# One fused GNN, attention and expert kernel: scores with the operands exchanged, rows ahead of the norm in V, two row turns and three weight chunks moved

## The chip, the cores and the metric

The kernel runs on one core of one Trainium2 chip. The metric is device microseconds of one execution, the median of several runs. Smaller is better.

## The reference

The input has 1250 rows of 1024 values; all is float32.

```python
xn = layernorm(x)
x = x + gnn(xn, edges, edge_weight, ...) + mix(xn, ...)
x = x + ffn(layernorm(x), router_w, ...)
```

The three parts, cut to what the change and the prediction speak of:

```python
# gnn: 21250 edges
h = sigmoid(x @ wenc.T + benc);  h2 = h @ conv_weight
agg = segment_sum(h2[src] * edge_weight[:, None], dst)
p = (agg + h @ lin_weight.T) @ wdec.T + bdec
# mix: 16 heads of 64
Q, K, V = ln(x @ Wq + bq), ln(x @ Wk + bk), ln(x @ Wv + bv)
phi_Q, phi_K = tanh(Q @ Wfq + bfq) + 1, tanh(K @ Wfk + bfk) + 1
q_probe = mean(Q heads, rows) / sqrt(64)
score = softmax(q_probe . K heads, over the rows and one row of zeros)
KV = (phi_K * score).T @ V;  out = phi_Q @ KV / (phi_Q . Ksum)
a = ln(out);  h = a + gelu(a @ W1 + b1) @ W2 + b2;  result h + x
# ffn: 8 experts, each takes the 256 rows with the highest router score
```

## The kernel before

The rows are ten blocks of 128 (T = 10, the last has 98). A weight matrix comes in chunks of 128 rows (c = 0 to 51: eight each for Q, K, FK, V and FQ, then four of W1, four of W2, four of W_dec). Each float32 operand is split in two values of the r-type (float32r) of TensorE, a high one and a low rest, and each product is three: high by high, high by low, low by high. The slots of the split weights are a ring in the tile W.

The program has these stages:

- Encoder and conv/lin products of the GNN, to about 160 us.
- Forty steps (main, n = 0 to 39): the passes Q, K, FK and V, ten blocks each. A step has eight k blocks of six products with 512 columns (L2368, L2369, L2371), and between them the side work of the step: after k = 2 the scores in FK steps (scores, L2282 and L2284: the x block is stationary, the columns of qp move; VectorE reads the result in scores_out, L1296 and L1297), after k = 4 the turn of the block before (L2254), after k = 5 a visit (five row blocks of gathered edges against a one-hot matrix, L2267 and L2268), after k = 6 the KV step of the block before in V (kv_step, L2347).
- VectorE in a step: step_sum (L1185, or L1190 where there is no norm), then rows_low, the low part of the five gathered row blocks of the visit of this step (L1111; two of them ahead of the norm in Q, K and V, three behind), step_norm (L1197 to L1213), the one-hot of the next visit (L1103) and the low part of weight chunks (L1026). ScalarE makes the squares and the square root (L1813, L1815), the high part of rows (L1866) and of chunks (L1765, in the tail L1971). POOL makes the low part of x (L766, L763) and issues the gathers.
- Five pairs of blocks in the pass FQ (fq_pair, products of 256 columns, L2504 to L2506). Pair 0 ends with the left-over edges, whose result is added to hout_d by a DMA. In pairs 1 to 3 after n = 0, 3 and 6 a block of hout is turned (turn_hout, L2313), but not at (1, 0). ScalarE stores it to hoT_d (hout_out, L1885), and SP loads the block after next behind that turn (load_hout, L556).
- Ten final steps (fin_step): W1 product of the block (L2447), attention product of the next (L2407), turn of the gelu (L2457), W_dec product (L2475 to L2477), W2 product (L2490) with the turn of the next block's `a` inside (L2419). VectorE adds b1 (L1458), takes the attention's quotient of the next block (L1399 to L1410), the low part of the gelu (L1463), the statistics of the norm (L926 to L958), and the sum with x (L1451).
- Router, lists and the eight experts, from about 1110 us.

The order on each engine is the order of the code: there is no scheduler. In the tail each chunk passes SP (load_chunk), ScalarE (tail_high, L1971) and VectorE (tail_low, L1350). Chunks are staged in the two halves of wraw, so chunk c may be loaded only when chunk c - 2 is split. Chunk 50 has a place of its own in zn. Chunk 51 is loaded behind the x block of the first final step and is split inside that step.

```python
elif c == NCH - 2:
    sp.wait_ge(bsum_ready, 1)
    sp.wait_ge(w_hi, UH + c - 1)
else:
    sp.wait_ge(w_split, UH + c - 1)
```

## Time and profile before

| what | value |
| --- | --- |
| median of three runs | 1378.34 us (1376.51 to 1382.59) |
| the profiled execution: its own time, its span | 1379.86 us, 1378.2 us |
| TensorE busy | 1318.5 us (96%) |
| VectorE, ScalarE, POOL busy | 868.4, 595.7, 450.3 us |
| mean granted clock of TensorE | 0.987 |
| mean DMA rate | 179 GB/s |
| VectorE waiting for TensorE's sums before L1190, FK steps | 58.6 us in 10 waits |
| cast and split of one chunk in the tail (L1971, L1350) | 1.05 and 1.23 us |
| time in the stages | forty steps to about 740 us, pairs to 871, final steps to about 1110 |

The profiled execution stands 1.5 us above the median. Its span is the time from the first to the last instruction. Busy TensorE time counts pipelined products, whose ends are modelled: the distance between two starts tells more than a duration. A granted clock of 1.00 is 2.4 GHz, 0.50 is 1.2 GHz.

### The profile page before, as it was taken

How to read it: one execution, taken by the hardware profiler on the slowest of the kernel's cores; microseconds unless marked ns; L12 is line 12 of the kernel's file. 1: busy time of each engine (PE TensorE's matmuls, PEld its weight loads, DVE VectorE, ACT ScalarE, POOL GpSimd, SP SyncE). 2: the span in 40 equal slices, each digit the busy share in tenths (PEclk: the TensorE clock that was granted, in tenths of full speed). 3: DMA queues.
4: the chain of work that ended last, by engine and by line, in shares of the span. 5: the costliest groups of instructions: out<-in, count | busy, mean ns of one | idle time of the engine just before them, and what ended most of it. 6: DMA issues, size and time to landing. Idle time of an engine off the chain costs nothing.

```text
span 1378.2 us, 19997 instructions
## 1 busy us (share of the span) xinstructions
PE 1318.5 (96%) x7389; PEld 1140.6 (83%) x7389; DVE 868.4 (63%) x1784; ACT 595.7 (43%) x909; POOL 450.3 (33%) x344
## 2 busy tenths in 40 slices
PE   5899999999999999999999999999999989999996
PEld 4788777778888888868889999788888879899985
DVE  5764489876666645657665312676767567776672
ACT  3333355556555545454434222433232223555652
POOL 1000255655655556655633212021211101111211
PEclk9999999999999999999999999999999998999998
DMA  7443566678777766675755664432323126888883
GB/s 217 167 164 127 168 205 192 202 180 275 226 225 196 252 173 188 193 222 166 203 155 174 186 218 158 145 118 88 129 76 118 43 77 225 241 246 262 234 264 57
DMA packets 85009, 246.48 MB, mean 179 GB/s; under 512 B 16715, under 2 KB 31402, under 8 KB 84924
## 3 DMA queue, kind: packets, MB, share of 16 engines
q1 hardware_dynamic: 46588, 138.31, 30.2%
q0 software_dynamic: 20912, 69.79, 21.4%
q10 hardware_dynamic: 17424, 37.25, 7.3%
q8 instruction: 53, 0.87, 0.2%
q14 instruction: 32, 0.26, 0.1%
HBM read 181.38 MB, written 63.93 MB: 178 GB/s over the span
## 4 chain that ended last, share of the span: by engine, by line
PE 79%; DVE 11%; ACT 5%; DMA 2%; issue 2%; ACTq 0%; POOLq 0%; SPq 0%; DVEq 0%
PE acc L2368 8%; PE acc L2369 8%; PE acc L2371 8%; PE mB L2267 2%; PE acc L2505 2%; PE acc L2506 2%; PE acc L2504 2%; PE mB L2268 2%; PE acc L2634 2%; PE acc L2636 2%; PE acc L2635 2%; ACT W L1866 2%; DVE lns L1199 1%; PE tp L2610 1%; DVE W L1111 1%
## 5 line engine op out<-in xcount | busy, mean ns | idle before, releaser
L2368 PE MATMUL acc<-W,xh_all 128*128 128x512 f32 x640 | 254.5, 398 | 1.2 <-DVE W L1026 1.2
L2369 PE MATMUL acc<-W,xh_all 128*128 128x512 f32 x640 | 249.6, 390 | 0.0
L777 POOL DMA_INDIRECT W<-h_d,edge_cols x170 | 171.3, 1007 | 181.3 <-PE mB L2268 138.9
L2371 PE MATMUL acc<-W,xl_all 128*128 128x512 f32 x640 | 197.6, 390 | 0.0
L1866 ACT ACTIVATE W<-W,edge_cols 128x500 fp32r<-128x500 f32 x170 | 106.4, 702 | 153.8 <-PE mB L2268 125.6
L766 POOL TENSOR_TENSOR xl_all<-raw,xh_all 128x1024 fp32r<-128x1024 f32 x40 | 96.6, 2415 | 200.6 <-ACT xh_all L1802 199.9
L1111 DVE SCALAR_TENSOR_TENSOR W<-W,edge_cols 128x500 fp32r<-128x500 f32 x170 | 156.6, 974 | 0.0
L2368 PEld LDWEIGHTS acc<-W,xh_all 128*128 128x128 f32 x640 | 120.2, 188 | 25.7 <-DVE W L1026 1.6
L2371 PEld LDWEIGHTS acc<-W,xl_all 128*128 128x128 f32 x640 | 120.1, 188 | 25.8
L2369 PEld LDWEIGHTS acc<-W,xh_all 128*128 128x128 f32 x640 | 120.4, 188 | 23.5
L1185 DVE SCALAR_TENSOR_TENSOR za<-acc,bias 128x1024 f32<-128x1024 f32 x30 | 36.7, 1224 | 83.0 <-PE acc L2371 82.8
L2634 PE MATMUL acc<-xh_all,W 128*128 128x256 f32 x256 | 74.4, 291 | 0.6 <-DVE xl_all L1641 0.6
L2636 PE MATMUL acc<-xl_all,W 128*128 128x256 f32 x256 | 73.8, 288 | 0.0
L2635 PE MATMUL acc<-xh_all,W 128*128 128x256 f32 x256 | 73.7, 288 | 0.0
L875 POOL DMA_INDIRECT raw<-xf_d,kv_sb x16 | 15.7, 984 | 145.6 <-PE tp L2624 82.5
L787 POOL DMA_INDIRECT hout_d<-kv_sb,row_i x34 | 59.4, 1746 | 5.7 <-issue 5.7
L886 POOL DMA_INDIRECT out_dram<-ot,kv_sb x16 | 26.5, 1656 | 98.0 <-DMA out_dram<-ot,kv_sb 69.2
L1802 ACT CAST xh_all<-raw 128x1024 fp32r<-128x1024 f32 x40 | 41.8, 1045 | 38.4 <-PE acc L2371 33.3
L840 POOL CAST xh_all<-raw 125x512 fp32r<-125x512 f32 x10 | 6.1, 611 | 158.2 <-PE acc L2492 155.3
L2504 PE MATMUL acc<-W 128*128 128x256 f32 x192 | 55.0, 286 | 0.0
L2506 PE MATMUL acc<-W 128*128 128x256 f32 x192 | 54.3, 283 | 0.0
L2505 PE MATMUL acc<-W 128*128 128x256 f32 x192 | 54.3, 283 | 0.0
(433 smaller groups left out, 3351.2 us busy)
## 6 DMA issues: line engine op xcount, KB each, us to landing
wraw<-in_L_ffn_w_dram SPq DMA_DIRECT2D x32, 512.0 KB
raw<-xT_d SPq DMA_DIRECT2D x30, 512.0 KB, 4.5
za<-in_L_ffn_w_dram SPq DMA_DIRECT2D x16, 512.0 KB
zn<-in_L_ffn_w_dram SPq DMA_DIRECT2D x16, 512.0 KB
xT_d<-ot ACTq DMA_DIRECT2D x10, 512.0 KB, 2.6
qT_d<-ot ACTq DMA_DIRECT2D x10, 512.0 KB, 4.7
kT_d<-ot ACTq DMA_DIRECT2D x10, 512.0 KB, 4.6
raw<-kT_d SPq DMA_DIRECT2D x10, 512.0 KB, 3.5
```

Source lines behind the costliest of these rows:

```text
L766: nc.gpsimd.tensor_tensor(xl[n % 2], raw[:, n % 2, :], xh[n % 2].bitcast(F32), ALU.subtract).then_inc(x_lo, 1)
L777: nc.gpsimd.indirect_dma_start(rows_at(v, k).bitcast(F32), None, h2_d[:, :], bass.IndirectOffsetOnAxis(ap=src_t[:, c:c + 1].bitcast(U32), ...
L1111: dve.scalar_tensor_tensor(rows_at(v, k), rows_at(v, k).bitcast(F32), w_t[:, c:c + 1], rows_hi_at(k).bitcast(F32), ALU.mult, ALU.subtract) ...
L1866: act.activation(rows_hi_at(k), rows_at(v, k).bitcast(F32), ACT.Copy, scale=w_t[:, c:c + 1]).then_inc(row_hi, 1)
L2368: pe.matmul(to, xh[u][:, xk], slot_hi(s, 512 * h, 512 * h + 512), start=k == 0, stop=False)
L2369: pe.matmul(to, xh[u][:, xk], slot_lo(s, 512 * h, 512 * h + 512), start=False, stop=False)
L2371: last = pe.matmul(to, xl[u][:, xk], slot_hi(s, 512 * h, 512 * h + 512), start=False, stop=k == KD - 1)
L2504: pe.matmul(fq_out[m], hi, x_hi_k, start=k == 0 and not (by_k(i) and m >= 4), stop=False, skip_group_check=True)
L2505: pe.matmul(fq_out[m], lo, x_hi_k, start=False, stop=False, skip_group_check=True)
L2634: pe.matmul(to, slot_hi(s, w, w + P), xh_all[:, xk], start=k == 0, stop=False)
L2635: pe.matmul(to, slot_lo(s, w, w + P), xh_all[:, xk], start=False, stop=False)
L2636: last = pe.matmul(to, slot_hi(s, w, w + P), xl_all[:, xk], start=False, stop=k == KD - 1)
```

## The change

The scores exchange their operands. The columns of qp (32 for the high and low part together, 16 for the high alone) are stationary, and 128 columns of the x block move, so the result is 32 rows by 128. VectorE copies it to za (scores_copy), and one more product turns it back and adds the two halves (fold_scores, after k = 6: the copy is stationary, a matrix of 32x16 with two ones a column moves). Then scores_out copies 128x16.

In V, VectorE makes all five row blocks of a visit ahead of the norm (ahead = 2 only for Q and K). ScalarE makes one square root of a constant in step 0, so the table is loaded there. In pair 1 the row turns 0 and 1 stand after n = 5 and n = 7 instead of 3 and 6, on TensorE (turn_hout) and ScalarE (hout_out). Chunks 49, 50 and 51 have places of their own in W, with their own semaphores; all three are loaded ahead of the x blocks and split in the last pair, and the final step has no split any more.

```diff
@@ -163,6 +162,7 @@
         sig = [edge_cols[:, 0:EMB], za[:, 1, 512:512 + EMB]]
         h2_out, hl_out = kv_sb[:, 0:EMB], kv_sb[:, 512:512 + EMB]
         agg_out = [kv_sb[:, 512 * v:512 * v + EMB] for v in range(2)]
+        sc_rows, sc_fold = za[0:2 * H, 1, 0:P], za[0:2 * H, 1, P:P + H]
         wd_in, wd_out = za[:, 1, 0:EMB], za[0:RE, 1, 512:1024]
         left_cmp = za[:, 1, 0:LB * NC].rearrange("p (b c) -> p b c", c=NC)
         LB2 = 2 * LB
@@ -343,7 +344,10 @@
         V0 = NS - T
 
         def staged(c):
-            return xf if c == NCH - 2 else wraw[:, c % 2, :]
+            if c < NCH - 3:
+                return wraw[:, c % 2, :]
+            o = EA + (c - NCH + 7) * D
+            return W[:, o:o + D].bitcast(F32)
 
         def kind_of(n):
             return PASSES[min(n // T, NP - 1)][0]
@@ -466,12 +470,12 @@
                 p, k = divmod(c, KD)
                 if c < 2:
                     sp.wait_ge(w_split, 4 + c + 1)
-                elif c == NCH - 2:
-                    sp.wait_ge(bsum_ready, 1)
-                    sp.wait_ge(w_hi, UH + c - 1)
+                elif c >= NCH - 3:
+                    sp.wait_ge(edge_used, NG)
                 else:
                     sp.wait_ge(w_split, UH + c - 1)
                 to = staged(c)
+                loaded = wraw_loaded[c % 2] if c < NCH - 3 else wdec_loaded[c - NCH + 3]
                 if p < NP:
                     d = sp.dma_start(to, PASSES[p][1][k * P:(k + 1) * P, :])
                 elif p == NP and k < KE:
@@ -481,10 +485,10 @@
                     d = sp.dma_start(to, W2[(k - KE) * P:(k - KE + 1) * P, :])
                 else:
                     a, b = ROWS[0]
-                    sp.dma_start(to[a:b, :], wdecT_d[k * RE + a:k * RE + b, :]).then_inc(wraw_loaded[c % 2], 16)
+                    sp.dma_start(to[a:b, :], wdecT_d[k * RE + a:k * RE + b, :]).then_inc(loaded, 16)
                     a, b = ROWS[1]
                     d = sp.dma_start(to[a:b, :], wdecT_d[k * RE + a:k * RE + b, :])
-                d.then_inc(wraw_loaded[c % 2], 16)
+                d.then_inc(loaded, 16)
 
             load_x_tile(0)
             for n in (0, 2):
@@ -650,13 +654,14 @@
             sp.wait_ge(s1_ready, 1)
             sp.wait_ge(stored[1], 16 * (3 * HT + 1))
             load_pq(1)
-            for c in (7, 8, 9, 10):
+            for c in (7, 8, 9):
                 load_chunk(KD * NP + c)
             sp.wait_ge(side_stored, 16 * (KD + T))
             sp.dma_start(b1_row, b1.partition_broadcast(P)).then_inc(b1_loaded, 16)
+            load_chunk(NCH - 2)
+            load_chunk(NCH - 1)
             sp.wait_ge(w_split, UH + NCH - 3)
             load_x(0, 0)
-            load_chunk(NCH - 1)
 
             def fin_step(t, u):
                 if not (isinstance(t, int) and t == 0):
@@ -671,8 +676,6 @@
                 if not is_last(t, T):
                     if not (isinstance(t, int) and t == 0):
                         store_x2(t - 1)
-                    else:
-                        sp.wait_ge(w_split, UH + NCH)
                     load_x(t + 1, 1 - u)
                 if is_last(t, T):
                     store_x2(t - 1)
@@ -1292,9 +1295,17 @@
 
                 t, u = n % T, n % 2
                 r = TAIL if t == T - 1 else P
-                dve.wait_ge(sc_ready, t + 1)
-                then(dve.tensor_copy(sc_half[0:r, u, :], mA[0:r, 0:H]))
-                dve.tensor_tensor(score[0:r, t, :], sc_half[0:r, u, :], mA[0:r, H:2 * H], ALU.add).then_inc(sc_read, 1)
+                dve.wait_ge(sc_ready, 2 * t + 2)
+                dve.tensor_copy(score[0:r, t, :], mA[0:r, P:P + H]).then_inc(sc_read, 1)
+
+            def scores_copy(n):
+
+                t = n % T
+                if t == 0:
+                    dve.wait_ge(side_turned, KD)
+                    dve.tensor_tensor(sc_fold, ident[0:2 * H, 0:H], ident[0:2 * H, H:2 * H], ALU.add)
+                dve.wait_ge(sc_ready, 2 * t + 1)
+                dve.tensor_copy(sc_rows, mA[0:2 * H, 0:P]).then_inc(sc_copied, 1)
 
             for n in range(NS + 1):
                 q = n - 1
@@ -1311,7 +1322,7 @@
                         softmax_part(1)
                     if n == V0 + 1:
                         softmax_part(4)
-                    ahead = 2 if kind_of(q) in NORMS else S
+                    ahead = 2 if kind_of(q) in TURNS else S
                     if visit_at(n) is not None:
                         rows_low(visit_at(n), range(ahead))
                     if kind_of(q) in NORMS:
@@ -1335,6 +1346,8 @@
                     left_table()
                 if n == T + 1:
                     finish_qprobe()
+                if n < NS and kind_of(n) == "FK":
+                    scores_copy(n)
             def plus_ones(i, half):
                 dve.wait_ge(tanh_done, T + KD * i + 4 * half + 4)
                 if by_k(i):
@@ -1457,8 +1470,6 @@
                 unless_first(dve, t, s4_ready, t)
                 dve.tensor_tensor(z1, mB[:, 0:MLP], b1_row, ALU.add).then_inc(z1_ready, 1)
                 def gelu_low():
-                    if isinstance(t, int) and t == 0:
-                        tail_low(NCH - 1)
                     dve.wait_ge(g_hi, t + 1)
                     dve.tensor_tensor(hlo_all[:, :], mB[:, :], hh_all[:, :].bitcast(F32), ALU.subtract).then_inc(g_lo, 1)
 
@@ -1508,7 +1519,7 @@
                 for half in range(2):
                     plus_ones(i, half)
                 if i == NQ - 1:
-                    for c in (9, 10):
+                    for c in (9, 10, 11):
                         tail_low(KD * NP + c)
 
             for i in range(NQ):
@@ -1929,6 +1940,7 @@
                     act.copy(bfq_col[:, :], mB[:, 5 * KD:6 * KD])
                     act.copy(bfk_col[:, 0, :], mB[:, 4 * KD:5 * KD]).then_inc(cols_ready, 1)
                     act.wait_ge(cols_ready, 1)
+                    act.activation(lns[:, 0, 3:4], epsc[:, 0:1], ACT.Sqrt)
                 if visit_at(n - 1) is not None:
                     agg_copy(visit_at(n - 1))
                 if n > 0 and kind_of(q) in NORMS:
@@ -1965,7 +1977,10 @@
 
             def tail_high(c):
                 in_two = 0 if c < NCH - KE else (c - (NCH - KE)) // 2 + 1
-                act.wait_ge(wraw_loaded[c % 2], 16 * (c // 2 + 1 + in_two))
+                if c < NCH - 3:
+                    act.wait_ge(wraw_loaded[c % 2], 16 * (c // 2 + 1 + in_two))
+                else:
+                    act.wait_ge(wdec_loaded[c - NCH + 3], 32)
                 chunk_free(act, c)
                 r = P if c < NCH - KE else RE
                 act.copy(slot_hi(ring(c), r=r), staged(c)[0:r]).then_inc(w_hi, 1)
@@ -2002,8 +2017,6 @@
             def fin_step(t, u):
                 act.wait_ge(z1_ready, t + 1)
                 act.activation(z1, z1, ACT.Gelu).then_inc(gelu_ready, 1)
-                if isinstance(t, int) and t == 0:
-                    tail_high(NCH - 1)
                 act.wait_ge(s4_ready, t + 1)
                 unless_first(act, t, fin_ready, t)
                 act.copy(hh_all[:, :], mB[:, :]).then_inc(g_hi, 1)
@@ -2034,8 +2047,8 @@
             for i in range(1, NQ - 1):
                 for n in range(KD):
                     pair_tanh(i, n)
-                    if n in (0, 3, 6) and (i, n) != (1, 0):
-                        hout_out(3 * (i - 1) + n // 3 - 1)
+                    if n in ((5, 7) if i == 1 else (0, 3, 6)):
+                        hout_out(n // 7 if i == 1 else 3 * (i - 1) + n // 3 - 1)
                     if i == 1 and n in (1, 3):
                         tail_high(C0 + 2 + n // 2)
                     if n in (2, 4):
@@ -2053,7 +2066,7 @@
             a_high(0)
             for n in range(KD):
                 pair_tanh(NQ - 1, n)
-            for c in (9, 10):
+            for c in (9, 10, 11):
                 tail_high(C0 + c)
             pair_store(NQ - 1)
             final_turns(act, fin_step)
@@ -2279,11 +2292,15 @@
                 for k in range(KD):
                     xk = slice(k * P, (k + 1) * P)
                     both, high = slice(2 * k * H, 2 * (k + 1) * H), slice(2 * k * H, 2 * k * H + H)
-                    pe.matmul(mA[:, 0:2 * H], xh[u][:, xk], qp[:, both], start=k == 0, stop=k == KD - 1,
+                    pe.matmul(mA[0:2 * H, 0:P], qp[:, both], xh[u][:, xk], start=k == 0, stop=k == KD - 1,
                               skip_group_check=True)
-                    last = pe.matmul(mA[:, 0:H], xl[u][:, xk], qp[:, high], start=False, stop=k == KD - 1,
+                    last = pe.matmul(mA[0:H, 0:P], qp[:, high], xl[u][:, xk], start=False, stop=k == KD - 1,
                                      skip_group_check=True)
                 last.then_inc(sc_ready, 1)
+
+            def fold_scores(n):
+                pe.wait_ge(sc_copied, n % T + 1)
+                pe.matmul(mA[:, P:P + H], sc_rows, sc_fold, start=True, stop=True).then_inc(sc_ready, 1)
 
             def spread_edge_row():
 
@@ -2384,6 +2401,8 @@
                         kv_step(n - V0 - 1)
                     if k == 2 and kind_of(n) == "FK":
                         scores(n)
+                    if k == 6 and kind_of(n) == "FK":
+                        fold_scores(n)
                     if k == 4 and n > 0 and kind_of(n - 1) in TURNS:
                         turn(n - 1)
                     if v is not None and k == 5:
@@ -2524,8 +2543,8 @@
                     if n == KD - 1:
                         left_visits()
                 elif i < NQ - 1:
-                    if n in (0, 3, 6) and (i, n) != (1, 0):
-                        turn_hout(3 * (i - 1) + n // 3 - 1)
+                    if n in ((5, 7) if i == 1 else (0, 3, 6)):
+                        turn_hout(n // 7 if i == 1 else 3 * (i - 1) + n // 3 - 1)
                 else:
                     if n == 0:
                         pe.wait_ge(kv_read, 2)
```

VectorE in an FK step, from the read of the scores of the block before to the next one. mA and acc are PSUM, W<-W is one row block. Before:

```order
L1296 COPY soft<-mA 128x16
L1297 TENSOR_TENSOR score<-soft,mA 128x16
L1190 TENSOR_TENSOR za<-acc,bias 128x1024
L1111 SCALAR_TENSOR_TENSOR W<-W,edge_cols 128x500 x5
L1103 TENSOR_TENSOR hw_all<-iota_f,edge_cols 128x640
L1026 TENSOR_TENSOR W<-wraw,W 128x1024
```

and now:

```order
L1299 COPY score<-mA 128x16
L1193 TENSOR_TENSOR za<-acc,bias 128x1024
L1114 SCALAR_TENSOR_TENSOR W<-W,edge_cols 128x500 x5
L1106 TENSOR_TENSOR hw_all<-iota_f,edge_cols 128x640
L1029 TENSOR_TENSOR W<-wraw,W 128x1024
L1308 COPY za<-mA 32x128
```

The two reads of mA became one, and a copy of 32x128 stands at the end of the step.

VectorE in a step of V, from the sum to the next sum. Before:

```order
L1185 SCALAR_TENSOR_TENSOR za,lns<-acc,bias 128x1024
L1188 TENSOR_SCALAR lns<-lns 128x1
L1111 SCALAR_TENSOR_TENSOR W<-W,edge_cols 128x500 x2
L1197 TENSOR_SCALAR lns<-lns 128x1
...
L1213 SCALAR_TENSOR_TENSOR ot<-za,lns,soft 128x16x64
L1111 SCALAR_TENSOR_TENSOR W<-W,edge_cols 128x500 x3
L1103 TENSOR_TENSOR W<-iota_f,edge_cols 128x640
```

and now:

```order
L1188 SCALAR_TENSOR_TENSOR za,lns<-acc,bias 128x1024
L1191 TENSOR_SCALAR lns<-lns 128x1
L1114 SCALAR_TENSOR_TENSOR W<-W,edge_cols 128x500 x5
L1200 TENSOR_SCALAR lns<-lns 128x1
...
L1216 SCALAR_TENSOR_TENSOR ot<-za,lns,soft 128x16x64
L1106 TENSOR_TENSOR W<-iota_f,edge_cols 128x640
```

The last three of the five rows moved ahead of the eight operations of the norm.

SP's queue ahead of the final steps, from the second load of phi_Q on. A W_dec chunk is two loads, 112 and 13 rows; edge_cols takes b1, in_x is the x block. Before:

```order
L630 DMA raw<-phiqT_d 128x1024
L481 DMA wraw<-in_L_mix_W_dram 128x1024
L484 DMA wraw<-wdecT_d 112x1024
L486 DMA wraw<-wdecT_d 13x1024
L484 DMA wraw<-wdecT_d 112x1024
L486 DMA wraw<-wdecT_d 13x1024
L484 DMA zn<-wdecT_d 112x1024
L486 DMA zn<-wdecT_d 13x1024
L656 DMA edge_cols<-in_L_mix_b_dram 128x512
L639 DMA wraw<-in_x_dram 128x1024
L484 DMA wraw<-wdecT_d 112x1024
L486 DMA wraw<-wdecT_d 13x1024
```

and now:

```order
L634 DMA raw<-phiqT_d 128x1024
L485 DMA wraw<-in_L_mix_W_dram 128x1024
L488 DMA wraw<-wdecT_d 112x1024
L490 DMA wraw<-wdecT_d 13x1024
L488 DMA W<-wdecT_d 112x1024
L490 DMA W<-wdecT_d 13x1024
L660 DMA edge_cols<-in_L_mix_b_dram 128x512
L488 DMA W<-wdecT_d 112x1024
L490 DMA W<-wdecT_d 13x1024
L488 DMA W<-wdecT_d 112x1024
L490 DMA W<-wdecT_d 13x1024
L643 DMA wraw<-in_x_dram 128x1024 x2
```

Chunk 49 waits for no split any more. Chunk 50 moved behind the load of b1, which waits for the last store to hoT_d, and chunk 51 moved ahead of the x block.

## Rows read from the trace of the kernel before

**Rows 1.** TensorE's waits, whole span: who it waited for, total us, times, longest.

```profile
PE acc L2475 <- DVE W L1350: 3.1, 1, 3.1
PE mB L2313 <- DMA W<-hout_d: 2.4, 1, 2.4
PE mB L2267 <- DVE W L1111: 1.5, 1, 1.5
```

**Rows 2.** Table by stretches, TensorE: us, busy, granted clock, DMA share, GB/s.

```profile
783.60:786.60 3.00, 3.00 (x16) 0.50 0.98 353
...
885.90:889.40 3.50, 3.50 (x10) 0.54 0.86 268
```

**Rows 3.** Timeline of TensorE, one FK step: start, us, engine, line, stationary*moving sizes.

```profile
462.15 0.18 PE L2282 MATMUL mA<-qp,xh_all 128*128 128x32 f32 x1
464.17 0.40 PE L2369 MATMUL acc<-W,xh_all 128*128 128x512 f32 x1
464.40 0.39 PE L2368 MATMUL acc<-W,xh_all 128*128 128x512 f32 x1
```

**Rows 4.** The chain that ended last, three pieces of the pairs: start, us.

```profile
759.94 0.12 PE acc L2506
777.20 4.71 DMA W<-hout_d
783.95 0.21 PE acc L2504
```

**Rows 5.** Timeline of TensorE around the two softmax products with short operands.

```profile
599.70 0.27 PE L2328 MATMUL mA<-ident,soft 128*16 128x128 f32 x1
600.04 0.39 PE L2369 MATMUL acc<-W,xh_all 128*128 128x512 f32 x1
...
606.92 0.63 PE L2371 MATMUL acc<-W,xl_all 128*128 128x512 f32 x2
607.49 0.39 PE L2331 MATMUL mA<-soft,ones 16*128 16x16 f32 x2
608.14 0.39 PE L2369 MATMUL acc<-W,xh_all 128*128 128x512 f32 x1
```

**Rows 6.** Timeline of TensorE and VectorE, first visit of V.

```profile
617.78 0.40 PE L2267 MATMUL mB<-W 128*128 128x500 f32 x1
622.24 0.39 PE L2368 MATMUL acc<-W,xh_all 128*128 128x512 f32 x1
...
616.06 1.38 DVE L1111 SCALAR_TENSOR_TENSOR W<-W,edge_cols 128x500 fp32r<-128x500 f32 x2
619.61 2.03 DVE L1111 SCALAR_TENSOR_TENSOR W<-W,edge_cols 128x500 fp32r<-128x500 f32 x3
```

**Rows 7.** Timeline of TensorE, the KV products of one V step.

```profile
623.63 1.50 PE L2347 MATMUL tp<-ot,zn 128*128 128x130 f32 x12
```

**Rows 8.** Timeline of ScalarE, VectorE and TensorE, first norm of Q.

```profile
170.80 1.28 ACT L1815 ACT_TABLE_LOAD   x1
...
172.68 2.74 DVE L1199 SCALAR_TENSOR_TENSOR lns<-lns 128x1 f32<-128x1 f32 x1
...
176.52 1.09 PE L2254 MATMUL tp<-ident,zn 128*128 128x128 f32 x8 [1.77 <-DVE zn L1202]
```

**Rows 9.** SP's waits, the chain, VectorE and TensorE, 850 to 895 us.

```profile
SPq L656 <- DMA hoT_d<-edge_cols: 3.9, 1, 3.9
...
875.22 6.69 DMA wraw<-wdecT_d
...
877.01 0.69 DVE L1458 TENSOR_TENSOR raw<-mB,edge_cols 128x512 f32<-128x512 f32 x1 [1.05 <-PE mB L2449]
880.37 0.41 DVE L1410 TENSOR_TENSOR za<-mA,rden 128x256 f32<-128x256 f32 x1
884.83 1.27 DVE L926 BATCH_NORM_STATS2 bn<-za 128x6 f32<-128x512 f32 x2
...
894.07 1.09 PE L2419 MATMUL tp<-ident,za 128*128 128x128 f32 x8 [0.20 <-DVE za L1428]
```

6 lines of the change are left out of this document (3 added, 3 removed).

## The prediction

> **What bounds the kernel now.** The page's first table comes first: TensorE is busy 1318.5 of 1378.2 us, so only what stands on TensorE's queue, or makes it wait, can move the end. The list of who waited for whom, for TensorE alone, is next: nearly all of its idle time has a name and a length. Three entries concern this change [rows 1]: 3.1 us at the W_dec product, 2.4 us at the first row turn (L2313), 1.5 us at one visit (L2267). TensorE's timeline then shows what such a wait costs beyond its own length, and the table by stretches shows the granted clock. After the 2.4 us wait the clock is 0.50 for 3 us, and after the 3.1 us wait it is 0.54 for 3.5 us [rows 2]: the engine had stood idle, and came back at 1.2 GHz. The reader should see there that a stall of 2 to 3 us costs 1.5 us more behind it.
>
> **Scores turned round.** Today the x block is the stationary operand and qp moves (32 or 16 columns). From the first score product (462.15) to the second product of the next group (464.17), less one normal step of 0.23, it takes 1.79 us for 16 products, 0.112 each [rows 3]. Afterwards qp is stationary, 32 or 16 columns wide, and 128 columns of x move. A product of 256 moving columns with a full load beside it is paced at 0.12 us [rows 4]: 0.107 for 256 columns at 2.4 GHz, and 0.013 over. For 128 columns that makes 0.053 + 0.013 = 0.066, if the narrow load hides beneath it. The one narrow load of the trace (16 columns) does: that 128-column product cost 600.04 - 599.70 - 0.23 = 0.11 us, no more than its plain f32 stream, and nothing waited around it [rows 5]. So 16 x 0.066 = 1.06, with 0.05 for the next full load that 0.066 doesn't cover: 1.11 instead of 1.79, a gain of 0.68 a step, 6.8 us in ten. Bounds: no product of the trace is paced much under 0.11, so the gain may be nothing; at best 0.056, and 8.4 us.
>
> The fold is new: one plain f32 product per step, 32 rows by 128 columns against 16 columns, so two instructions. Nearest is the softmax's 16-row product: the pair before it was due to end at 606.92 + 0.46 = 607.38, and the second normal product after it starts at 608.14, so 608.14 - 0.23 - 607.38 = 0.53 us for two instructions, with the array idle before each load [rows 5]. Ten folds: 5.3 us. Lower bound: two narrow paces of 0.11, 2.2 us. The operands of most rows have all or nearly all rows, and show no such stall, but 32 rows are nearer to 16: I take 5.3. **Net: 1.5 us gained** (6.2 gained to 5.8 lost). VectorE gives two small operations for one copy of 32x128, and it stands idle 5.9 us in each of these steps (table above); the fold comes one block of 1.4 us before that idle ends, so its copy is 4.5 us early. The new wait holds up nothing.
>
> By the Trainium skill (TensorE: Matmul & The Clock Gate, Back-to-back issue gap) pairs of load and 128-column product sustain about 81 ns. By that 16 x 0.081 + 0.05 = 1.35, a gain of 4.4 instead of 6.8, and the total below would be 2.4 us worse. The same page (LDWEIGHTS) says that a load costs by columns, P/1.2 ns, and the same for 32 rows as for 128: by that the fold is 0.21, and the total 3.2 us better. The 0.53 us of the row speaks against the second.
>
> **V's rows ahead of its norm.** In the first visit of V, TensorE's ten products begin at 617.78 and the next block at 622.24: 4.46 us, where ten at 0.23 take 2.27. VectorE had made two rows (616.06), then the norm, and the last three from 619.61 [rows 6]. With all five in front, at 0.68 us each, they end at 619.5, each just ahead of its products. The norm (2.2 us, from 617.44 to 619.61) then ends at 621.7, and TensorE wants it 2.19 earlier than 623.63 [rows 7], at 621.4: 0.3 us of new wait. **1.8 us gained**; the six later visits show no wait [rows 1], and their norm is wanted 2 us after its new end. Without a gain if the row activations were late, 0; at most 2.2.
>
> **The early Sqrt.** The table load (1.28 us at 170.80) stands between the first square of Q and its norm; one 128x1 operation of that norm then took 2.74 us, and TensorE waited 1.77 [rows 8]. Without the load that operation starts 1.28 earlier, at 171.4, and can be past before whatever stretched it begins. **1.8 us gained** (1.3 to 1.8).
>
> **Row turns later in the second pair.** The 2.35 us wait for the hout load goes [rows 1], and with it the slow stretch: 0.50 over all of its 3 us and a little beyond [rows 2], where products took 0.21 for 0.12 [rows 4], so 1.5 us. The turns themselves stay. A block n is 24 products of 0.12, 2.9 us, so at n = 5 the load has had 5.8 us more, where it was 2.4 late. The load of block 2 now goes out after that turn and is wanted three blocks, 8.6 us, later; such a load took 4.7 [rows 4]. SP's x loads queued behind it are for the pair after. ScalarE's cast of W1, queued behind hout_out's wait, comes earlier. **3.9 us gained** (3.0 if the clock dips elsewhere, 4.2).
>
> **Last three wdec chunks.** Now the last lands 6.69 us after its issue at 875.22, and VectorE, done with the norm of tile 1 at 880.78, does its split and the gelu's before it starts the statistics at 884.83. Without it: 880.78 + 0.69 = 881.5, so tile 1's chain is 3.3 us earlier, and its turn 890.8 for 894.07 [rows 9]. TensorE gains 3.1 and 1.6 (3.5 us at 0.54) and wants the turn at 889.2; it waits 1.6 there. So at most 3.3 of 4.7 are kept. But the loads of chunks 50 and 51 now stand behind SP's wait for the last hoT store, which was 3.9 us long while it shared the engines with the chunks in front [rows 9]. If it is short now, they go out at about 868 and land 6.7 us later, near 875; the last cast and split (1.05 and 1.23, table above) then end at 877.5, and the b1 addition, at 877.01 today, is 0.5 late. **2.8 us gained.** If the wait stays, they land at 879, and the third rival holds.
>
> **Sum.** 1.5 + 1.8 + 1.8 + 3.9 + 2.8 = 11.8. The profiled execution took 1379.9: 1368.1. The median of the runs shown is 1.5 us below it, which would make it 1366.6; I say **1367**.
>
> **Rivals.**
> (1) A short moving operand of this kind streams slower than one column a cycle: the x blocks are r-type, and the trace has 256 columns and more, or 32 and less hidden under a load, nothing between. If it cost what plain f32 costs, two instructions of 0.11 (12 in 1.50 us [rows 7]), 16 products take 3.55 instead of 1.79: with 0.05 and the fold 2.3 us a step lost, 23 in ten, and the total is 1379.9 - 10.3 + 23.4 = 1393, 1391 against the median: **slower**. It decides from 0.14 us a product. Against it: the first score product, whose load was in place, lasts only 0.18 us [rows 3]; but ends are modelled. 0.13.
> (2) The pitch stays 0.11 because something other than the load sets it: 10 x (0.53 + 0.05) lost, so 1379.9 - 10.3 + 5.8 = 1375.4, 1374 against the median. For it: no pair in the trace runs faster. 0.12.
> (3) The wait moves from the W_dec product to the gelu: chunks land at 879, the b1 addition comes at 881.4, tile 1's norm behind it, its statistics at 884.8 as now: nothing gained, and TensorE's 4 us idle brings the slow clock again, 1.6. 1368.1 + 2.8 to 4.4: 1371 to 1372. 0.16.
> (4) The named waits only move on to the next late thing (VectorE's norm in V, the hout loads of pair 3), so half of the gain stays: 1373. 0.05.
> My forecast has 0.54.
>
> **Numbers.** The range takes the best and worst of the scores net and rivals 2 to 4: 1361.5 to 1376; rival 1 lies outside. What a measurement here can tell from no change is about 0.5%, 6.9 us: under 1371.4 counts as faster. That is the forecast but for its upper edge, and half of rival 3 and a little of 4: 0.64. Within 0.5%: rival 2, the rest of 3 and 4, 0.22. Slower: rival 1 with its edge, 0.14.
>
> **What would show it.** Score products 0.06 to 0.07 us apart, 0.11 in rival 2, over 0.14 in rival 1. About 0.5 us around each fold, with an idle ahead of its load. Ten products of the first V visit in 2.3 us. No wait and no slow clock near the first hout turn. At the end, no wait at the W_dec product, one of 1 to 2 us at the turn of tile 1; an idle of 4 us before the gelu's turn would be rival 3, and a clock of 0.5 behind the 1.6 us wait would take 1.6 us back. The forecast is wrong if the scores in FK steps grow, or if the end shows the same 894 less only what came before.

## The result, and the profile after

The changed kernel takes 1374.35 us (median of 8 runs, 1372.87 to 1380.93) where the kernel before takes 1378.89 on the same chip: a ratio of 0.9963, with a 95% interval of 0.9949 to 0.9977. That is 4.5 us, or 0.2 to 0.5% faster, where 11.8 us were forecast. The profiled execution took 1373.98, with a span of 1372.3: 5.9 below that of the kernel before. In the traces, moves of the same TensorE product between before and after show where:

| stretch | forecast, us gained | read from the two traces |
| --- | --- | --- |
| encoder, to 170 us | 0 | -1.7, a slow clock at 40 to 50 us |
| first two norms of Q | 1.8 | 0.8 |
| scores in ten FK steps | 6.8 | 8.0 |
| fold in ten FK steps | -5.3 | -5.3 |
| V visits | 1.8 | 1.8 |
| pairs | 3.9 | 1.9 |
| first final step | 2.8 | 2.3 |
| router and experts | 0 | -1.3 |

The rows sum to 6.5; smaller moves between them, -0.6 in all, make the 5.9. Some 0.3 of those stand right behind the folds, so from the sum of one FK step to that of the next the kernel gains 0.23 us, 2.3 in ten, for the 1.5 of the forecast.

TensorE's waits in the changed kernel: total us, times, longest.

```profile
PE tp L2267 <- DVE zn L1205: 6.8, 10, 1.2
...
PE mB L2330 <- ACT edge_cols L1896: 1.8, 1, 1.8
...
PE tp L2438 <- DVE za L1441: 1.5, 1, 1.5
PE mB L2476 <- ACT raw L2019: 1.4, 2, 1.2
```

The waits for W_dec, for hout and for V's rows [rows 1] are gone, and three others stand in their place: one for ScalarE's copy of a turned block in the pairs (L2330), and two in the first final step (L2438, and 1.2 us of L2476).

The table by stretches of TensorE: us, busy, granted clock, DMA share, GB/s.

```profile
40.00:50.00 10.00, 7.88 (x33) 0.83 0.70 255
780.00:790.00 10.00, 10.00 (x87) 1.00 0.62 206
880.00:890.00 10.00, 7.84 (x38) 1.00 0.13 44
1100.00:1300.00 200.00, 192.47 (x1307) 0.95 0.73 213
```

Both slow stretches of [rows 2] are at 1.00 now. But the mean clock is 0.986, where it was 0.987: there is a slow stretch at 40 to 50 us, which the profiled execution before did not have, and 0.95 over the experts where before has 0.96 for the same 200 us.

TensorE's timeline, one FK step's scores and one fold.

```profile
463.00 0.22 PE L2295 MATMUL mA<-xh_all,qp 128*32 128x128 f32 x1
...
463.89 0.22 PE L2297 MATMUL mA<-xl_all,qp 128*16 128x128 f32 x1
...
464.23 0.39 PE L2386 MATMUL acc<-W,xh_all 128*128 128x512 f32 x1
...
471.28 0.63 PE L2388 MATMUL acc<-W,xl_all 128*128 128x512 f32 x2
471.83 0.39 PE L2303 MATMUL mA<-za 32*128 32x16 f32 x2
...
472.50 0.40 PE L2386 MATMUL acc<-W,xh_all 128*128 128x512 f32 x1
```

The 16 score products begin 0.06 us apart (463.00 to 463.89 is 15 steps). From the first of them to the second product behind them, less one step of 0.23, it takes 464.23 - 0.23 - 463.00 = 1.00 us, where [rows 3] gave 1.79. The fold by the same reckoning: the pair ahead is due to end at 471.28 + 0.46 = 471.74, and 472.50 - 0.23 - 471.74 = 0.53.

TensorE's and VectorE's timelines, first visit of V.

```profile
616.56 0.40 PE L2280 MATMUL mB<-W 128*128 128x500 f32 x1
...
618.83 0.39 PE L2385 MATMUL acc<-W,xh_all 128*128 128x512 f32 x1
...
614.83 3.33 DVE L1114 SCALAR_TENSOR_TENSOR W<-W,edge_cols 128x500 fp32r<-128x500 f32 x5
618.09 0.14 DVE L1200 TENSOR_SCALAR lns<-lns 128x1 f32<-128x1 f32 x1
```

Ten products now take 618.83 - 616.56 = 2.27 us for the 4.46 of [rows 6], and the norm begins behind the five rows. Of the 2.2 us gained, 0.4 are gone again behind the KV products of the same step, which want the later norm: the forecast had 0.3.

POOL's and VectorE's timelines, first two norms of Q.

```profile
177.20 2.40 POOL L769 TENSOR_TENSOR xl_all<-raw,xh_all 128x1024 fp32r<-128x1024 f32 x1
...
185.74 2.42 POOL L769 TENSOR_TENSOR xl_all<-raw,xh_all 128x1024 fp32r<-128x1024 f32 x1
...
173.11 0.22 DVE L1202 SCALAR_TENSOR_TENSOR lns<-lns 128x1 f32<-128x1 f32 x1
...
185.78 2.40 DVE L1202 SCALAR_TENSOR_TENSOR lns<-lns 128x1 f32<-128x1 f32 x1
```

The operation that took 2.74 us [rows 8] takes 0.22 in the first norm. But the same operation of the second norm ends at 188.18, just as POOL's split of 185.74 does (188.16). In the kernel before it took 0.94 there. Both of its long operations ended with a split as well: the 2.74 us at 175.42 (split 175.39), the 0.94 at 186.85 (186.83).

### The profile page after: what moved, and what is told of

Its sections match the earlier page's. It is cut to its first block, busy times and chain, and to the rows that moved or that the text cites. A ratio compares the mean times of both kernels' runs of the same rounds, so it can differ in the third digit from the quotient of the medians.

```text
span 1372.3 us, 20038 instructions
## 1 busy us (share of the span) xinstructions
PE 1315.6 (96%) x7409; PEld 1134.8 (83%) x7409; DVE 870.0 (63%) x1785; ACT 596.8 (43%) x910; POOL 453.2 (33%) x344
## 4 chain that ended last, share of the span: by engine, by line
PE 77%; DVE 10%; ACT 6%; DMA 4%; issue 2%; ACTq 0%; POOL 0%; SPq 0%; POOLq 0%; DVEq 0%
PE acc L2385 8%; PE acc L2386 7%; PE acc L2388 7%; PE mB L2281 2%; PE mB L2280 2%; PE acc L2653 2%; PE acc L2654 2%; PE acc L2655 2%; PE acc L2525 2%; PE acc L2524 2%; PE acc L2523 2%; ACT W L1877 2%; PE tp L2629 1%; DVE lns L1202 1%; PE mB L2466 1%
## 5 line engine op out<-in xcount | busy, mean ns | idle before, releaser
L780 POOL DMA_INDIRECT W<-h_d,edge_cols x170 | 174.1, 1024 | 176.6 <-PE mB L2281 132.6
L878 POOL DMA_INDIRECT raw<-xf_d,kv_sb x16 | 15.7, 984 | 145.6 <-PE tp L2643 82.1
```

What stands on the lines that cost most here:

```text
L780: nc.gpsimd.indirect_dma_start(rows_at(v, k).bitcast(F32), None, h2_d[:, :], bass.IndirectOffsetOnAxis(ap=src_t[:, c:c + 1].bitcast(U32), ...
```

## Experiments

Times are medians; each ratio is to the kernel before on the same chip. "Slow clock" is (1 - mean granted clock) times the span, as a mean over the runs: what the clock withheld, whether TensorE needed it or not. The clock is listed to 0.001, 1.4 us.

| kernel | us | ratio, 95% interval | slow clock, us |
| --- | --- | --- | --- |
| before (chips of the runs below) | 1378.8 to 1379.9 | 1 | 17.5 to 18.7 |
| changed kernel | 1374.35 | 0.9963, 0.9949 to 0.9977 | 18.4 |
| e1 no early Sqrt | 1376.31 | 0.9979, 0.9967 to 0.9990 | 19.1 |
| e2 turns at 3 and 6 | 1371.93 | 0.9947, 0.9932 to 0.9962 | 15.5 |
| e3 scores and V as before | 1379.43 | 1.0000, 0.9990 to 1.0009 | 18.9 |
| e4 chunks ahead of b1 | 1371.71 | 0.9951, 0.9935 to 0.9966 | 17.8 |
| e5 copy ahead of the tanh | 1371.34 | 0.9939, 0.9926 to 0.9952 | 14.8 |
| e6 fold of 128 rows | 1370.65 | 0.9936, 0.9923 to 0.9948 | 20.1 |
| e7 norm without two tensors | 1370.13 | 0.9934, 0.9921 to 0.9946 | 18.6 |
| e8 e4 to e7 together | 1363.04 | 0.9875, 0.9859 to 0.9892 | 15.7 |
| e9 before, late turns alone | 1381.75 | 1.0018, 1.0009 to 1.0027 | 19.4 |
| e10 e8, turns at 3 and 6 | 1363.87 | 0.9893, 0.9878 to 0.9907 | 16.3 |
| e11 e8, no early Sqrt | 1365.11 | 0.9897, 0.9883 to 0.9910 | 17.2 |
| e12 fold of 64 rows | 1373.29 | 0.9961, 0.9949 to 0.9974 | 17.6 |
| e13 e9 and copy ahead | 1380.05 | 0.9998, 0.9986 to 1.0011 | 18.5 |
| e14 before, copy ahead | 1379.71 | 0.9998, 0.9985 to 1.0011 | 18.7 |
| e15 three loads later | 1370.84 | 0.9944, 0.9927 to 0.9960 | 17.6 |
| e16 e8, three loads later | 1362.00 | 0.9873, 0.9856 to 0.9890 | 15.0 |

### Why the later turns gave less than forecast

The chain that ended last, in the changed kernel: start, us.

```profile
783.39 7.72 DMA hoT_d<-edge_cols
...
791.19 0.59 ACT edge_cols L1896
...
792.54 9.23 DMA phiqT_d<-ot
...
802.32 0.58 ACT edge_cols L1896
...
803.04 0.67 PE mB L2330 x4
```

Turns are counted from pair 1, so the fourth is that of n = 3 in pair 2. ScalarE stores the first turned block at 783.39, and that store lands 7.72 us later. The second turn comes only 5.8 us behind the first, and its copy, which writes the tile that is being stored, waits until 791.19; the phi_Q store stands behind it. That store takes 9.23 us more; the next pair's first tanh waits for it, the copy stands behind the tanh, and the fourth turn behind the copy. The first theory (A) took this queue for the cause.

In the kernel before, ScalarE's copy and the fourth turn that needs it:

```profile
807.28 0.58 ACT L1885 COPY edge_cols<-mB 125x512 f32<-125x512 f32 x1
...
808.00 0.56 PE L2313 MATMUL mB<-ident,W 128*125 128x128 f32 x3
```

The copy ends at 807.86, 0.14 us before the turn starts.

**e2**: the changed kernel, on TensorE and ScalarE:

```diff
-if n in ((5, 7) if i == 1 else (0, 3, 6)):
+if n in (0, 3, 6) and (i, n) != (1, 0):
```

> The changed kernel with the row turns of pair 1 back at n = 3 and 6. Theory A (the later turns remove 2.35 us of wait and 1.6 us of slow clock, but the second store of hoT now stands ahead of the phi_Q store and makes it 2.4 us late, which is the 1.82 us wait at the fourth turn): the first turn waits 2.3 to 2.7 us with a clock of 0.5 behind it, no wait at the fourth turn; pair 1 and 2 together 1.9 us longer, total about 1376. Theory B (the engines of the DMA are full either way, so the waits only change place): a wait at the fourth turn stays at 1 us or more, total 1378.

TensorE's waits, 760 to 812 us:

```profile
PE mB L2330 <- DMA W<-hout_d: 2.2, 1, 2.2
...
PE mB L2330 <- ACT edge_cols L1896: 0.6, 1, 0.6
```

The first turn waits 2.2 us again and the fourth still 0.6. The median is 2.4 us lower (the intervals overlap a little), where both theories had it higher. But this does not show that the later turns cost time. From the left-over edges to the end of pair 2 this trace is 0.9 us longer than that of the changed kernel; it is shorter where the edit changes nothing, in the encoder by 1.3 us and over the experts by 3.1, and the runs of e2 had 2.9 us less slow clock. The clock stays at 1.00 behind the 2.2 us wait here, so the 1.5 us that the forecast added to that wait are not in every execution.

**e9**: the same edit the other way round, on the kernel before.

> The kernel before with one part of the change alone, the row turns of pair 1 after n = 5 and 7. Theory A (the part removes a wait of 2.35 us and 1.6 us of slow clock at the first turn, and a wait of 2 to 3.5 us for ScalarE's copy, with a slow clock behind it where it is over 2.5 us, comes at the fourth): pairs 1 and 2 are 0 to 2 us shorter; total 1377 to 1379. Rival (alone it gives the 3.9 us of the prediction, and only together with the other parts does it lose them): no wait at the fourth turn, total 1375.

Its wait at the fourth turn, and the clock behind it:

```profile
PE mB L2313 <- ACT edge_cols L1885: 2.8, 1, 2.8
```

```profile
800.00:810.00 10.00, 7.18 (x55) 0.92 0.63 228
810.00:820.00 10.00, 10.00 (x79) 0.91 0.49 161
```

Up to 796 us TensorE is 4.2 us earlier against the kernel before, as forecast. The wait of 2.8 us and a clock of 0.92 and 0.91 over 20 us take all of it back: the trace of pairs 1 and 2 is even to within 0.3 us. The measured time is slower, 1381.75 for 1378.82, by more than both theories allowed. The slow clock explains 1.4 us of the 2.9; what the rest is stays open.

**e5**: the changed kernel on ScalarE, in pairs 2 and 3:

```diff
+if i > 1 and n == 0:
+    hout_out(3 * (i - 1) - 1)
 pair_tanh(i, n)
-if n in ((5, 7) if i == 1 else (0, 3, 6)):
+if n in ((5, 7) if i == 1 else (3, 6)):
```

> The changed kernel with ScalarE's copy of a turned hout block ahead of the tanh of the first block in pairs 2 and 3, where that tanh waits for the phi_Q store of the pair before. Theory A (the wait at the fourth turn, 1.82 us here and 2.2 to 3.4 in three further kernels, is only there because the copy that frees the turn's bank stands behind a tanh that waits for a store of 10 us): the wait at L2330 goes or is under 0.5 us, pairs 1 and 2 are 1.5 to 2 us shorter than in the changed kernel and show no slow clock; at the gelu's turn up to half of it comes back as wait. Total 1372 to 1373. Rival (the copy then waits as long for the store of the block before it, since the DMA engines are full): the wait stays over 1 us, total 1374.

The time is 3.0 us below the changed kernel's, as if theory A were right, but its trace shows TensorE waiting 1.2 us for the tanh at the next product instead, and gains 1.0 us in the pairs. The slow clock is 3.5 us less, enough for all of the difference (and the intervals overlap a little). **e13** and **e14** put the same edit on the kernel before, with and without the later turns.

> The kernel before with the later turns and with ScalarE's copy ahead of the tanh of the first block in pairs 2 and 3. Theory A (the fourth turn's wait is what takes back the forecast 3.9 us): no wait at the fourth turn, pairs 1 and 2 are 3 to 4 us shorter than before, total 1375 to 1376.5. Theory B (the later turns cost 2.5 us in some other place as well): pairs shorter by 3 to 4 us, total 1378 or more.

> The kernel before with that order of ScalarE alone, turns at n = 3 and 6. In the kernel before the copy was ready 0.14 us ahead of the fourth turn, so there is nothing to gain: pairs as before, the wait of 2.3 us at the first turn stays, total 1379 (1378 to 1380). If it gains over 2 us, the order of ScalarE and not the place of the turns is what counts, and theory A is in doubt.

TensorE's waits in e13:

```profile
PE acc L2506 <- ACT ot L1907: 1.7, 1, 1.7
...
PE mB L2315 <- ACT edge_cols L1885: 0.7, 1, 0.7
```

Without its copy in the way the fourth turn waits 0.7 us, and the product behind it 1.7 us for the tanh; the clock is 0.92 and then 0.74 over the 20 us from 800. Neither kernel gains. **Theory A falls**: what holds TensorE is not the order of ScalarE's queue but the landing of the phi_Q store, whichever instruction stands first behind it. An earlier issue does not help either. Its issue was 2 us earlier in e4 than in the changed kernel (790.1 for 792.1), and it landed 0.5 us earlier. SP issues three loads, 1.5 MB, 2 to 3 us ahead of that store, and the DMA share is 0.99 from 791 to 799 us in the changed kernel (theory C).

**e15**: SP's row of ba and chunks 4 and 5 move from pair 2 to behind the first hout load of pair 3:

```diff
 if i > 1:
     load_hout(3 * i - 4)
+if i == 3:
+    sp.wait_ge(kv_read, 2)
+    load_row(bias[:, 1, :], ba)
+    for c in (4, 5):
+        load_chunk(KD * NP + c)
```

> The changed kernel with the load of one row (ba) and of weight chunks 4 and 5 of the tail (1.5 MB in all) on SP moved from pair 2's queue position, 2.4 us ahead of the phi_Q store, to behind the first hout load of pair 3. Theory C (the store is late because these loads fill the DMA engines; 1.5 MB at 400 GB/s are 3.9 us): the phi_Q store lands 5 to 7 us after its issue instead of 9 to 11, the wait at the fourth turn (1.8 to 3.4 us) goes and with it the slow clock behind it, and the later turns give what was forecast; total 1371 to 1372.5. Rival (the store is slow by itself, or waits for the x loads issued before it): it still lands 9 us after its issue, wait as now, total 1374.

ScalarE's timeline in e15, the store's issue and the tanh that waits for it:

```profile
792.38 0.85 ACTq L1924 DMA_DIRECT2D phiqT_d<-ot  x2
...
799.13 0.47 ACT L1918 ACTIVATE ot<-acc,bfq_col 128x256 f32<-128x256 f32 x1 [7.12 <-DMA phiqT_d<-ot]
```

799.13 - 792.38 = 6.8 us for 9.8 (792.14 to 801.95) in the changed kernel, with no wait and a clock of 1.00 in the pairs. TensorE gains 2.0 us there; some 0.6 of them are lost again in the first final step, where the gelu's turn waits 1.9 us and the clock falls to 0.83 over 870 to 880 us. The median is 3.5 us lower, with intervals that overlap. So the three loads made the store late: its second half lands 6.2 us after its issue for 9.2, and in e16, the same edit on e8, 6.7 for 9.5. The DMA share from 791 to 799 us fell from 0.99 to 0.67. Whether the store was late because the engines were full, or because the loads stood ahead of it in them, no run tells.

**e10**, all four edits with the turns at 3 and 6:

> The kernel with all four edits, and the turns of pair 1 back at n = 3 and 6. Theory A (with the copy ahead of the tanh nothing late is left in pairs 1 and 2, so the later turns now keep what they remove): a wait of 2.2 us at the first turn is back, in this or that execution with a slow clock of 1.6 us behind it; 1 to 3 us slower than with all four, 1364 to 1366. Rival (the stores fill the DMA engines whatever the turns do): same as all four, 1363.

The first turn waits 2.0 us again, with no slow clock. The intervals of e8 and e10 overlap: with the store still slow, the place of the turns is worth 0.8 us or nothing. The two traces have the later turns 1.3 us ahead in the pairs.

### The norm of Q

**e1** takes out `act.activation(lns[:, 0, 3:4], epsc[:, 0:1], ACT.Sqrt)`.

> The changed kernel without the square root of a constant in step 0. Theory A (the early table load is worth its own length at the first norm of Q, and the new 1.06 us wait at the second norm comes from POOL's split standing beside the norm there, not from the early load): the table load is back ahead of the first norm, the first turn waits 1.3 to 1.8 us longer, and the second turn's wait stays or changes with the place of POOL's split; total 0 to 2 us above the changed kernel (1374 to 1376.5). Theory B (the load in step 0 pushes back ScalarE's store of h and with it all gathers, and costs as much as it gives): the gathers start 1 to 2 us earlier than in the changed kernel, no wait at the second turn, total 1374 or a little less. Either way any slow clock about 45 us is a matter of the execution and not of this edit.

POOL's split and VectorE's operation in the first norm of e1:

```profile
174.25 2.38 POOL L769 TENSOR_TENSOR xl_all<-raw,xh_all 128x1024 fp32r<-128x1024 f32 x1
...
173.64 3.02 DVE L1202 SCALAR_TENSOR_TENSOR lns<-lns 128x1 f32<-128x1 f32 x1
```

The operation lasts 3.02 us and ends at 176.66, the split at 176.63. The first turn waits 2.1 us, the second not at all, where the changed kernel waits 0 and 1.1: the trace has the early load worth 2.1 - 1.1 = 1.0 us. The medians have it at 2.0, with intervals that overlap; the gathers began 2.5 us earlier than in the changed kernel, which speaks for a part of theory B. In e2 and e4, with the early Sqrt, they began as early, so that was the landing of h in the one execution.

The gain is not the same in every execution. e9 and e14 have no early Sqrt either, and there the first norm's operation took 0.22 us and the first turn did not wait: POOL's split came 1.4 us behind the operation, where it came 0.3 us behind it in the kernel before and 0.6 in e1. Their second turn then waited 1.2 and 1.1 us. With the early Sqrt the operation comes 1.3 us sooner, and in none of the profiles with it was the first one held.

**e7** writes both operations of the norm that read two 128x1 tensors in another form:

```diff
-then(dve.scalar_tensor_tensor(r1, r0, half, r0, ALU.mult, ALU.mult))
-then(dve.scalar_tensor_tensor(r2, r1, 1.5, r0, ALU.add, ALU.mult))
+then(dve.tensor_scalar(r1, r0, half, r0, ALU.mult, ALU.mult))
+then(dve.tensor_scalar(r2, r1, 1.5, r0, ALU.add, ALU.mult))
```

> The changed kernel with the two 128x1 operations of the norm that read two tensors written as tensor_scalar with the second operand as a scalar per row (same arithmetic, same operands). Theory A (an operation of VectorE with two tensor inputs waits until a running split of POOL is over, and the others don't; the 2.4 to 2.7 us of 128x1 operations are that): each takes 0.15 to 0.25 us in every step, the wait for zn L1205, 6.8 us in ten, falls to under 2 us. Total about 1369. Rival (VectorE is slow beside POOL whatever the form): the operation still takes 0.6 to 2.5 us, total 1374.

POOL's split, the operation and the next large one in the third norm, and TensorE's waits for the norm:

```profile
197.49 2.40 POOL L769 TENSOR_TENSOR xl_all<-raw,xh_all 128x1024 fp32r<-128x1024 f32 x1
...
197.45 0.28 DVE L1202 TENSOR_SCALAR lns<-lns 128x1 f32<-128x1 f32 x1
...
198.01 2.44 DVE L1205 TENSOR_SCALAR zn<-za,lns 128x1024 f32<-128x1024 f32 x1
```

```profile
PE tp L2267 <- DVE zn L1205: 2.8, 3, 1.3
```

The first two start within 0.04 us, and the operation takes 0.28 us where it took 2.47 in the changed kernel. It takes 0.27 or 0.28 in all 30 norms; the wait falls from 6.8 us in ten to 2.8 in three, and the time by 4.2 us. But the hold is not gone, it moved. The next operation of that norm, with 128x1024 elements and one tensor input, takes 2.44 us where it takes 0.81 alone, and ends at 200.45, 0.56 behind the split (199.89). From the first of these operations to the end of that one it is 3.0 us where the changed kernel has 3.5, so the rival (VectorE is slow beside POOL whatever the form) is right for the large operation. In V, where the operation was not held, the new form costs 0.1 us a step. The Trainium skill (VectorE: DVE Perf Modes, Two Vector instructions with no wait between them) has the second of two tensor inputs read through an interface that VectorE shares with GpSimd; the held operation of the changed kernel agrees.

**e11** is e8 without the early Sqrt.

> The kernel with all four edits, without the square root in step 0. Theory A (the 1.28 us of the table load only reached TensorE because they pushed the norm's held operation under POOL's split; without held operations the norm has 2 us to spare at the first turn): no wait over 0.3 us at the first turn, total as with all four, 1363. Rival (the load is on the path by itself): the first turn waits 1 to 1.3 us, total 1364.3.

No wait at the first turn, as theory A had it, but one of 0.7 us at the second; 2.1 us slower than e8, with intervals that overlap. Here too the two traces differ by 1.0 us up to the third norm. Two kernels without the early load were both some 2 us slower, each not clearly: whether it is worth more than the 1.0 us of the traces is open.

### Scores, fold and V

**e3** is the changed kernel with scores, fold and V's row order of before.

> The changed kernel with the scores of before (x stationary, two operations on VectorE, no fold) and with two of five V rows ahead of the norm. Theory A (the trace of after is right: 0.80 us a step gained, 0.55 lost at the fold, 1.9 us in the first V visit): from the first to the last FK step TensorE takes 2.5 us longer, the first V visit 1.9 us longer with a wait of 1.5, total 4.4 above the changed kernel, about 1378.7. Rival (the folds' cost is hidden in part by what ran before, so undoing them changes less): FK steps 1 us longer or less, total 1377.

The ratio is 1.000 for 0.9963: these parts are worth 5.1 us and the rest of the change nothing that can be measured. Its trace is 2.3 us longer in the FK steps and 1.8 in the first step of V, with the wait of 1.5 back, as theory A had it.

**e6** and **e12** change the rows of the fold (for e12, 64 in place of all):

```diff
-sc_rows, sc_fold = za[0:2 * H, 1, 0:P], za[0:2 * H, 1, P:P + H]
+sc_rows, sc_fold = za[:, 1, 0:P], za[:, 1, P:P + H]
-dve.tensor_tensor(sc_fold, ident[0:2 * H, 0:H], ident[0:2 * H, H:2 * H], ALU.add)
+dve.tensor_tensor(sc_fold, ident[:, 0:H], ident[:, H:2 * H], ALU.add)
```

> The changed kernel with the fold over all 128 rows of za instead of 32 (the rows from 32 on of the matrix of ones are zero, so they add nothing). Theory A (the 0.55 us of a fold comes from its 32 rows: the array drains before weights with fewer rows are loaded, and before full ones follow): the fold costs 0.11 to 0.2 us, 3.5 to 4.4 us less in ten steps, total about 1370.5. Theory B (it comes from the 16 moving columns and the two passes of plain f32, whatever the rows): 0.5 us, total 1374.

> The changed kernel with the fold over 64 rows. 32 rows cost 0.55 us a fold by the shift of what follows, 128 rows 0.22. Theory A (any load with fewer than 128 rows lets the array drain): 0.5 to 0.55, total as the changed kernel. Theory B (the cost falls with each row group filled): 0.35 to 0.45, 1 to 2 us less in ten steps.

TensorE's timeline, one fold of 128 rows in e6, then one of 64 in e12:

```profile
469.67 0.63 PE L2388 MATMUL acc<-W,xl_all 128*128 128x512 f32 x2
470.13 0.29 PE L2303 MATMUL mA<-za 128*128 128x16 f32 x2
...
470.59 0.40 PE L2386 MATMUL acc<-W,xh_all 128*128 128x512 f32 x1
```

```profile
454.73 0.61 PE L2388 MATMUL acc<-W,xl_all 128*128 128x512 f32 x2
455.28 0.39 PE L2303 MATMUL mA<-za 64*128 64x16 f32 x2
...
455.93 0.39 PE L2386 MATMUL acc<-W,xh_all 128*128 128x512 f32 x1
```

470.59 - 0.23 - (469.67 + 0.46) = 0.23 us with 128 rows; 455.93 - 0.23 - (454.73 + 0.46) = 0.51 with 64, as with 32 (both 0.51 to 0.53 in all ten folds). So twice the 32 rows do not help, and all 128 do; what lies between 64 and 128 no run shows. Ten folds make 3.0 us, and the FK steps of e6 are 3.3 shorter; its median is 3.7 us below the changed kernel. The Trainium skill (TensorE: Matmul & The Clock Gate, LDWEIGHTS) has a load of 32 rows cost the same as one of 128. The stream around the product does not cost the same here, 0.53 us for 0.23, and the measurement decides.

### The first final step

The changed kernel: SP's wait for the last hoT store, ScalarE's cast of chunk 51, VectorE's last split and b1 addition, and the two products of TensorE that wait.

```profile
SPq L660 <- DMA hoT_d<-edge_cols: 8.3, 1, 8.3
...
871.41 1.05 ACT L1986 CAST W<-W 125x1024 fp32r<-125x1024 f32 x1 [0.94 <-DMA W<-wdecT_d]
...
872.49 1.23 DVE L1363 TENSOR_TENSOR W<-W 125x1024 fp32r<-125x1024 f32 x1 [0.76 <-ACT W L1986]
873.64 0.68 DVE L1471 TENSOR_TENSOR raw<-mB,edge_cols 128x512 f32<-128x512 f32 x1
...
875.04 0.66 PE L2476 MATMUL mB<-ident,raw 128*128 128x128 f32 x4 [1.23 <-ACT raw L2019]
...
886.85 1.09 PE L2438 MATMUL tp<-ident,za 128*128 128x128 f32 x8 [1.49 <-DVE za L1441]
```

The hoT store left ScalarE at 859.22 and b1's load left SP at 863.19, so SP got on as early as the forecast had hoped (863, in this kernel's time). But the two chunks behind it went out 2.3 us apart, since SP was held 1.8 us in the second part of chunk 50. Chunk 51's cast waited 0.94 us for its load, its split ended at 873.72, and the b1 addition stood behind that split: 1.6 us later behind TensorE than in the kernel before, where 0.5 was forecast. The gelu's turn waited 1.23 us.

**e4** moves `load_chunk(NCH - 2)` and `load_chunk(NCH - 1)` ahead of SP's wait and the load of b1.

> The changed kernel with the loads of chunks 50 and 51 ahead of SP's wait for the last hoT store. Theory A (that wait is why the two chunks land late, VectorE splits the last one until 873.7 and the b1 addition and the gelu come 1.2 us late): the wait of 1.23 us at the gelu's turn goes, the wait at the turn of tile 1 stays at 1.5 to 2.5, since VectorE's chain from the statistics begins at most 1.2 us earlier; total 1 to 1.4 us below the changed kernel, 1373. Rival (the DMA engines are full of phi_Q loads there and the hoT store slows, so b1 comes late instead): the wait at the gelu's turn stays 1 us or grows, total 1374 to 1375.

SP's and TensorE's waits in e4:

```profile
SPq L662 <- DMA hoT_d<-edge_cols: 9.0, 1, 9.0
```

```profile
PE tp L2438 <- DVE za L1441: 1.8, 1, 1.8
```

The three splits now run one behind another and the gelu's turn waits for nothing; the turn of tile 1 waits 1.8 us, as theory A had it. The store does take longer, 6.6 us from ScalarE's issue to SP's next one (860.28 to 866.87) where it took 4.0 (859.22 to 863.19), but b1 was not late. The median is 2.6 us lower, with intervals that overlap; the trace gives 1.1 to this stretch.

### Together

**e8** has the edits of e4, e5, e6 and e7; **e16** has those and e15's.

> The changed kernel with four edits: chunks 50 and 51 loaded ahead of b1, the copy ahead of the tanh, the fold over 128 rows, the norm without two-tensor operations. If each gives what its own theory says and they don't meet: 1.2 + 1.8 + 3.9 + 5 = 12 us below the changed kernel, 1362.5. If the tail takes back what comes ahead of it (the gelu's turn waits for loads that don't come earlier), 1365 to 1367.

> The kernel with the four edits and the three loads later. Theory C: the wait of 1.1 us for the tanh in pair 2 goes, 1 to 1.5 us below all four, 1361.5 to 1362. Rival: same, 1363. A new wait in pair 3, where the 1.5 MB now stand ahead of the x loads, would show as TensorE waiting for xl_all or xh_all near 825 us.

e8 takes 1363.04, 11.3 below the changed kernel, where the four alone gave 2.6 + 3.0 + 3.7 + 4.2 = 13.5 and their theories 12. e16 takes 1362.00, the fastest, 1.3% below the kernel before, but its interval overlaps e8's. In its trace no wait is left in pair 2, and none is new in pair 3.

## Why the prediction was wrong

- **Where the 5.9 us went.** The trace gained 5.9 of the 11.8. The turns fell short by 2.0, the first norms by 1.0, the last chunks by 0.5; the scores gave 1.2 more, and small moves took 0.6. The other 3.0 lie in the encoder and the experts, which the change does not touch and where this execution's clock was lower: a difference between executions that the sum had at nothing.
- **Row turns: the step that failed**, the largest miss among the terms of the sum. That "the 2.35 us wait for the hout load goes" held, and the sum of 3.9 us did not. The prediction followed SP's queue past the turn, but of ScalarE's only one cast, and left out the two hoT stores and the phi_Q store behind them. In the kernel before, ScalarE's copy was done 0.14 us before TensorE reached the fourth turn, and that cover should have been named. TensorE came 4.2 us earlier, and the copy it needs stands behind the phi_Q store, which lands late with 1.5 MB of loads ahead of it (e15). The traces give 1.9 us in the changed kernel and nothing in e9; beside the same kernel with the early turns it is 0.9 (changed kernel and e2) and 1.3 (e8 and e10). The medians show no gain clear of the intervals (e2, e9, e10), but e2 and e9 differ in slow clock as well. The mechanism was rival 4 (the waits move on to the next late thing), which had named the hout loads of pair 3 and a chance of 0.05.
- **Scores**: the mechanism was right and the pitch smaller than forecast: 1.00 us for the 1.11, so 8.0 gained for 6.8. The fold was 0.53, as read from the softmax's 16-row product: the row was near enough, with 32 rows or 16. Rivals 1 and 2 (a pitch of 0.22 or 0.11) are out. The Trainium skill's 81 ns for a pair of load and 128-column product (TensorE: Matmul & The Clock Gate, Back-to-back issue gap) does not hold for these loads of 16 and 32 columns: 0.06 us.
- **V**: right, in its gain of 1.8 and nearly in the new wait (0.4 for 0.3).
- **Early Sqrt**: the first wait went, as forecast. The prediction left open "whatever stretched it", and that was the miss: POOL's split, whose end the operation waits for, and which comes in every step of Q and met the second norm. 0.8 us for 1.8. That the first wait went was partly luck: e9 and e14 lost it without the early Sqrt.
- **Last chunks**: 2.3 for 2.8. The addition of b1 came 1.6 us late for the 0.5 of the forecast, since the last chunk was issued 2.3 us behind the one before it. This is rival 3 by halves: the wait moved to the gelu's turn, but for 1.2 us and with no slow clock.
- **The clock**: the sum took 3.1 us for two slow stretches removed and added none. Over all runs the changed kernel's clock is no better (18.4 us withheld for 17.5 to 18.7). The profile before had one at 780 us; waits of 2.2 us in e2 and 2.0 in e10 and e14 at that place brought none. The stretch behind the W_dec wait came back in e14 (0.83 over 880 to 890 us) and not in e9 or e13. So neither stretch is in every execution of a kernel with these waits. The stretch at 40 to 50 us stands in the profiles of the changed kernel, e1, e3, e6, e9 and others, and not in those of e2, e4, e5, e7 and e8: it goes with the execution, behind a wait for the encoder's weights of 3.8 us or more where the others have 3.5 or less.

## What to carry to other kernels

Before a wait on the critical engine is booked as gained, take the next instruction there that waits on each other engine, and read by how little it was in time: a margin of 0.14 us is the next bound. When two stores come closer together, follow the storing engine's queue to its next store, and when a store is slow, look for loads issued just ahead of it that nobody needs yet. A tiny operation that takes 2 us beside another engine's long one is worth a rewrite in another form before anything is moved around it; then see whether the next operation is held instead. And when two medians differ by 2 us, look in the traces where: a difference in stretches that the edit does not touch is not the edit's.
